# Attention statistics: VectorE aggregates them and GpSimd takes the power -1/2, ahead of its residual and weight work

## Chip, cores, metric

The kernel runs on one core of one Trainium2 chip. The metric is the device time of one execution in microseconds (us), as the median of repeated runs; lower is better.

## What is computed

Four stages in a row on x of shape (2, 2048, 256), each with a residual: a banded attention without softmax, a mixture of experts, a linear attention, and the mixture again. The change touches the first stage alone:

```python
def _layernorm(x, axis=-1, eps=1e-05):
    m = jnp.mean(x, axis=axis, keepdims=True)
    v = jnp.var(x, axis=axis, keepdims=True)
    return (x - m) / jnp.sqrt(v + eps)
...
qkv = x @ W_qkv + b_qkv
q, k, v = jnp.split(qkv, 3, axis=-1)
scores = jnp.einsum('bid,bjd->bij', q, k) / scale
scores = scores * _band_mask(T, ATTN_SPAN, x.dtype)[None, :, :]
out = jnp.einsum('bij,bjd->bid', scores, v)
return _layer_norm(out, ln_w, ln_b)
...
x = x + _L0_attn_a_ref(_layernorm(x, axis=-1), ...)
x = x + _L0_ffn_ref(_layernorm(x, axis=-1), ...)
```

## The kernel before

The 4096 rows of x are cut into 8 groups (`GROUPS`, called G in the stage) of 4 tiles (`GT`) of 128 rows. The function `attention` writes out each engine's program by hand, and the engines meet at semaphores. Every engine runs a loop over steps g = 0 to G + 2. An engine executes its instructions strictly in the order written: one that waits holds up all behind it on the same engine.

What the parts of step g do, by engine:

- **VectorE** (`block.vector`): `front(g+1)` (L482) normalises the input rows of the next group; `measure_x`, `measure_out`, `measure_residual` (L458, L464, L470) take raw statistics (BN_STATS) of input rows, attention outputs and residual rows into `st`; `moments_of` turns the statistics of up to 12 tiles at once into mean and reciprocal deviation with the helper `moments` (L176 to L192: 18 small instructions, most waiting for the one before, three Newton rounds among them); `shift_of_residual` (L487) writes a bias for ScalarE; `out_rows(g-2)` (L495) normalises the attention's output of group g-2 into `n_sb`; `take_v(g)` (L516) moves the v projection of group g out of PSUM; `masked` (L531 to L537) applies the band mask to the scores of group g-1; `left` (L523) makes the low part of the transposed rows. In the step after the last, `last_rows` (L503, L507) does the residual of the last group on VectorE.
- **TensorE** (`block.tensor`): `project(g)` (q, k and v, L243 to L248), `turn(g+1)` (transposes, L226), then for group g-1 `scores` (L673, L677) and `values` (L688, L689) of its four tiles, with `turn_1(g-3)` between, and `logits(g-3)` (L711) at the end.
- **ScalarE** (`block.scalar`): `take_q_k(g)`, `normalise_1(g-3)` (L408, waits for the shift), `copy_rows(g+1)` (L378), `round_weights(g, 0)` (L392), `take_out(g-1, 0)` and `(g-1, 1)` (L399), `take_turned(g-3)` (L417), `take_out(g-1, 2)` and `(g-1, 3)`, `round_weights(g, 1)`.
- **GpSimd** (`block.gpsimd`): `add_bias(g)` (L601), `left_of_weights(g-1)` (two instructions, L617), `residual(g-2)` (L606, L611, waits for `n_sb`).
- **SyncE** (`block.sync`): loads of x first; in step g `low_out(g-1)`, `row_out(g-3)` and `x_out(g-2)`.

Beside the attention the stage prepares the weights of the 8 experts (w1 and w2) for the mixture. The buffer `stage` has one place for w1 and one for w2. For expert e, in turn: SyncE loads both places (L237), ScalarE rounds them (`round_weights(e, 0)` and `(e, 1)` into `w1_hi`, `w2_hi`), GpSimd subtracts the rounded part in place (`left_of_weights(e)`), SyncE stores what is left (L335), and only then may the next expert's load write the place. SyncE's order in `low_out` is: store w1, store w2, load w1 of the next expert, load w2.

```python
def low_out(e):
    for p, w in ((0, w1), (1, w2)):
        sp.wait_ge(s_left, 2 * e + p + 1)
        sp.dma_start(low[p][e, :, :], stage[:, p, :]).then_inc(s_low[p], 16)
    if e < EXPERTS - 1:
        for p, w in ((0, w1), (1, w2)):
            sp.wait_ge(s_low[p], 16 * e + 16)
            stage_weights(sp, stage, p, w, e + 1, s_stage[p])
```

In `values(g, t)` TensorE waits until ScalarE has emptied the output bank used two tiles earlier (`s_os`).

Of the kernel before, what the change touches and what calls it, by code (L numbers as in the profile page):

```python
# [18 lines left out]
ALU = mybir.AluOpType  # L19
# [3 lines left out]
P = 128  # L23
# [4 lines left out]
GT = 4  # L28
# [3 lines left out]
LN_EPS = 1e-5  # L32
# [82 lines left out]
def _program(nc, ctx, x, w_qkv, bqkv_cols, b_qkv, ln_w, ln_b, wq_t, bq_cols, wk_t, b_k, wv_t, b_v, wo_t, b_o,  # L115
# [137 lines left out]
    def attention(logit):  # L253
        G = GROUPS
        with ExitStack() as c:
# [107 lines left out]
            def _(act):  # L363
# [37 lines left out]
                def normalise_1(g):  # L401

                    act.wait_ge(s_sh, g + 1)
                    if g >= 2:
                        act.wait_ge(s_rout[g % 2], 16 * (g // 2))
                        act.wait_ge(s_tt, g - 1)
                    for t in range(GT):
                        act.activation(rows1[:, g % 2, t, :], x_sb[:, g * GT + t, :], ACT.Identity,  # L408
                                       scale=rs[:, 2 * GT + t:2 * GT + t + 1], bias=shift[:, t:t + 1]).then_inc(s_rows1, 1)

                def take_turned(g):

# [34 lines left out]
            def _(dve):  # L447
# [21 lines left out]
                        dve.wait_ge(s_res, GT * g + t + 1)  # L469
                        steps.did(dve.bn_stats(st[:, 2 * GT + t, :], x_sb[:, g * GT + t, :]))  # L470

                def moments_of(lo, hi):

                    steps.wait()
                    moments(dve, steps, hi - lo, of=st, at=lo)

                def front(g):

                    if g >= 2:
                        dve.wait_ge(s_xt, g - 1)  # L480
                    for t in range(GT):
                        dve.tensor_scalar(rows[:, g % 2, t, :], x_sb[:, g * GT + t, :], mean[:, t:t + 1], rs[:, t:t + 1],  # L482
                                          ALU.subtract, ALU.mult).then_inc(s_rows, 1)

                def shift_of_residual():

                    dve.scalar_tensor_tensor(shift[:, :], mean[:, 2 * GT:3 * GT], -1.0, rs[:, 2 * GT:3 * GT],  # L487
                                             ALU.mult, ALU.mult).then_inc(s_sh, 1)

                def out_rows(g):  # L490

                    if g >= 1:
                        dve.wait_ge(s_res, GT * g)
                    for t in range(GT):
                        dve.tensor_scalar(n_sb[:, t, :], o_sb[:, g % 2, t, :], mean[:, GT + t:GT + t + 1], rs[:, GT + t:GT + t + 1],  # L495
                                          ALU.subtract, ALU.mult).then_inc(s_n, 1)

                def last_rows(g):

                    dve.wait_ge(s_res, GT * g)  # L500
                    dve.wait_ge(s_xb, g + 1)
                    for t in range(GT):
                        dve.scalar_tensor_tensor(n_sb[:, t, :], o_sb[:, g % 2, t, :], mean[:, GT + t:GT + t + 1], lw[:, :],  # L503
                                                 ALU.subtract, ALU.mult).then_inc(s_n, 1)
                    for t in range(GT):
                        dve.wait_ge(s_n, GT * g + t + 1)
                        dve.scalar_tensor_tensor(x_sb[:, g * GT + t, :], n_sb[:, t, :], rs[:, GT + t:GT + t + 1], x_sb[:, g * GT + t, :],  # L507
                                                 ALU.mult, ALU.add).then_inc(s_res, 1)

                def take_v(g):  # L510

                    if g >= 2:
                        dve.wait_ge(s_o, GT * (g - 1))
                    for h in range(2):
                        dve.wait_ge(s_v, 2 * g + h + 1)
                        dve.tensor_tensor(v_sb[:, g % 3, 2 * h:2 * h + 2, :], bank[4 + h][:, :].rearrange("p (t n) -> p t n", t=2),  # L516
                                          bv_sb[:, :].unsqueeze(1).to_broadcast([P, 2, D]), ALU.add).then_inc(s_vs, 1)
# [27 lines left out]
                                      bg_sb[:, :].unsqueeze(1).to_broadcast([P, GT, EXPERTS]), ALU.add).then_inc(s_lgs, 1)  # L545

                measure_x(0)
                moments_of(0, GT)
                front(0)
                dve.wait_ge(s_whi, 1)  # L550
                dve.tensor_tensor(w_lo[:, :, 0:2 * D], w_sb[:, :, 0:2 * D], w_hi[:, :, 0:2 * D].bitcast(F32), ALU.subtract).then_inc(s_wlo, 1)
# [4 lines left out]
                moments_of(0, GT)  # L556
                dve.wait_ge(s_cst, 16)
                dve.wait_ge(s_b, 16 * 7)
                for g in range(G + 3):
                    if g + 1 < G:  # L560
                        front(g + 1)
                    if g + 2 < G:
                        measure_x(g + 2)
                    if g >= 4:
                        keep_logits(g - 4)
                    if 2 <= g < G + 2:
                        measure_out(g - 2)
                    lo = 0 if g + 2 < G else GT if g < G + 2 else 2 * GT
                    hi = 3 * GT if g >= 3 else 2 * GT if g >= 2 else GT
                    if g >= 4:  # L570
                        dve.wait_ge(s_rows1, GT * (g - 3))
                    moments_of(lo, hi)
                    if g >= 3:
                        shift_of_residual()
                    if 2 <= g < G + 1:
                        out_rows(g - 2)
                    elif g == G + 1:
                        last_rows(g - 2)
                    if g < G:
                        take_v(g)  # L580
                    if 1 <= g <= G:
# [47 lines left out]
            def _(pe):  # L629
# [1126 lines left out]
```

## Time and profile before

| what | value |
|---|---|
| runs | 1036.57, 1038.27, 1038.51 us, median 1038.27 |
| profiled execution | 1036.16 us, its span in the trace 1034.4 us |
| mean granted TensorE clock | 0.907 of full speed |
| busy share of the span: PE, PEld, VectorE, ScalarE, GpSimd | 85%, 74%, 59%, 42%, 49% |
| attention stage | from 0 to about 205 us of the span |
| rest (mixture, linear attention, mixture) | from there to the end |

The profile is of one execution. Busy time is the time in which an engine has an instruction in work; PE is TensorE's matrix multiply, PEld its weight load, DVE is VectorE, ACT is ScalarE, POOL is GpSimd, SPq is SyncE's queue of DMA issues. A row's brackets give how long the engine had been idle and what ended the idle time. Merged rows (x2, x4) give the whole time from the first start to the last end. The granted clock is in parts of 2.4 GHz, so 0.50 is 1.2 GHz.

### The profile page before, as it was taken

The page shows a single profiled execution, that of the slowest core. Times are in us where ns is not written, and L with a number is a line of the kernel's source. Part 1 is how long each engine was busy: PE and PEld are TensorE (multiplying, and loading weights), DVE is VectorE, ACT ScalarE, POOL GpSimd, SP SyncE. Part 2 cuts the span into 40 slices and gives each one's busy share as a digit, 9 for nine tenths or more (in the row PEclk, how much of TensorE's full clock was granted, in tenths as well). Part 3 has the DMA queues.
Part 4 walks back from the last instruction along what each step waited for, and adds up shares of the span by engine and source line. Part 5 has one row for each costly group of instructions (what it writes and reads, how often), then busy time and mean ns, then how long its engine had stood idle before and what let it go on. Part 6 is the DMA issues. An engine that isn't in the chain of part 4 may idle for free. (4 is left out here: it accounts for less than half of the span.)

```text
span 1034.4 us, 20149 instructions
## 1 busy us (share of the span) xinstructions
PE 881.6 (85%) x5496; PEld 764.7 (74%) x5496; DVE 607.1 (59%) x1563; ACT 437.1 (42%) x859; POOL 506.0 (49%) x344
## 2 busy tenths in 40 slices
PE   5989997457999999999169996958379999999994
PEld 4789996325999999999157786954149999999993
DVE  7886754483555565655066655863636555565652
ACT  2445553222555555555023332304325555555552
POOL 1457563004777777786222320000025777777873
PEclk9999998556999999999679997989659999999997
DMA  9554452294444444454350000238943445444543
GB/s 309 201 167 160 164 183 103 63 359 140 73 74 78 80 74 74 73 83 64 73 152 20 0 0 1 82 122 264 332 178 64 73 75 78 79 76 77 82 71 36
DMA packets 85008, 115.26 MB, mean 111 GB/s; under 512 B 15344, under 2 KB 71280, under 8 KB 84400
## 3 DMA queue, kind: packets, MB, share of 16 engines
q0 software_dynamic: 27264, 37.82, 22.8%
q1 hardware_dynamic: 54976, 74.38, 21.2%
q10 hardware_dynamic: 2672, 1.85, 0.6%
q8 instruction: 51, 0.84, 0.3%
q14 instruction: 45, 0.37, 0.1%
HBM read 66.81 MB, written 47.22 MB: 110 GB/s over the span
## 5 line engine op out<-in xcount | busy, mean ns | idle before, releaser
L1128 POOL DMA_INDIRECT m_xg<-row_table,m_idx x142 | 159.3, 1122 | 275.3 <-POOLq L903 156.4
L1233 DVE TENSOR_TENSOR m_ht_lo<-m_ht,m_ht_hi 128x512 fp32r<-128x512 f32 x142 | 98.4, 693 | 147.6 <-ACT m_ht L1185 147.6
L1184 ACT ACTIVATE m_ht_hi<-bank 128x512 fp32r<-128x512 f32 x142 | 85.0, 599 | 207.7 <-PE bank L1281 207.7
L1135 POOL DMA_INDIRECT sum<-m_y_sc,m_idx x71 | 115.9, 1632 | 42.1 <-SPq L1157 19.2
L1135 POOL DMA_INDIRECT out_x<-m_y_sc,m_idx x71 | 113.5, 1599 | 42.7 <-SPq L1157 23.1
L243 PE MATMUL bank<-w_hi,m_ht_hi 128*128 x568 | 102.0, 301 | 1.5 <-ACT m_ht_hi L1184 1.5
L243 PE MATMUL bank<-w_hi,m_xt_hi 128*128 x284 | 102.2, 441 | 1.1 <-ACT m_xt_hi L1171 1.1
L1219 DVE TENSOR_TENSOR m_h<-bank,m_b 128x512 f32<-128x512 f32 x142 | 97.0, 683 | 5.6 <-PE bank L248 5.5
L1227 DVE TENSOR_TENSOR m_y<-bank,m_b 128x256 f32<-128x256 f32 x142 | 60.3, 424 | 57.9 <-PE bank L248 57.9
L248 PE MATMUL bank<-w_hi,m_ht_lo 128*128 x568 | 90.7, 281 | 0.0
L248 PE MATMUL bank<-w_hi,m_xt_lo 128*128 x284 | 90.3, 399 | 0.0
L245 PE MATMUL bank<-m_w_lo,m_ht_hi 128*128 x568 | 90.0, 280 | 0.0
L245 PE MATMUL bank<-m_w_lo,m_xt_hi 128*128 x284 | 89.7, 397 | 0.0
L1281 PE MATMUL bank<-cst,m_h 128*128 128x128 f32 x568 | 85.5, 273 | 1.0 <-DVE m_h L1219 1.0
L1185 ACT ACTIVATE m_ht<-bank 128x512 f32<-128x512 f32 x142 | 84.2, 593 | 0.0
L243 PEld LDWEIGHTS bank<-w_hi,m_ht_hi 128*128 128x128 f32 x568 | 76.6, 190 | 2.1 <-issue 1.9
L248 PEld LDWEIGHTS bank<-w_hi,m_ht_lo 128*128 128x128 f32 x568 | 76.8, 188 | 0.4
L245 PEld LDWEIGHTS bank<-m_w_lo,m_ht_hi 128*128 128x128 f32 x568 | 76.9, 188 | 0.0
L1171 ACT ACTIVATE m_xt_hi<-bank 128x256 fp32r<-128x256 f32 x142 | 54.7, 385 | 49.9 <-PE bank L1247 31.2
L1192 ACT ACTIVATE m_y_sc<-m_y,m_xg 128x256 f32<-128x256 f32 x142 | 72.5, 510 | 3.8 <-DVE m_y L1227 3.8
L1281 PEld LDWEIGHTS bank<-cst,m_h 128*128 128x128 f32 x568 | 65.1, 140 | 2.5 <-DVE m_h L1219 2.1
L1206 DVE TENSOR_TENSOR m_xt_lo<-bank,m_xt_hi 128x256 fp32r<-128x256 f32 x142 | 58.8, 414 | 10.4 <-ACT m_xt_hi L1171 10.3
(203 smaller groups left out, 1671.6 us busy)
## 6 DMA issues: line engine op xcount, KB each, us to landing
m_w_lo<-w_low SPq DMA_DIRECT2D x8, 2048.0 KB, 11.9
a_stage<-in_w SPq DMA_DIRECT2D x16, 512.0 KB, 4.1
w_low<-a_stage SPq DMA_DIRECT2D x16, 512.0 KB, 2.9
a_x_sb<-in_x SPq DMA_DIRECT2D x8, 512.0 KB, 9.4
sum<-a_x_sb SPq DMA_DIRECT2D x8, 512.0 KB, 2.9
row_table<-a_rows_sb SPq DMA_DIRECT2D x8, 512.0 KB, 3.3
m_b<-in_b SPq DMA_DIRECT2D x2, 2048.0 KB, 12.6
b_x_sb<-sum SPq DMA_DIRECT2D x8, 512.0 KB, 3.8
```

What stands on the lines that cost most here:

```text
L243: pe.matmul(to, hi(k), w_hi(k), start=(k == 0), stop=False)
L245: pe.matmul(to, hi(k), w_lo(k), start=False, stop=False)
L248: mm = pe.matmul(to, lo(k), w_hi(k), start=False, stop=(k == chunks - 1))
L1128: pool.indirect_dma_start(xg[s % RING][:, :], None, table, bass.IndirectOffsetOnAxis(idx[:, s:s + 1], 0)).then_inc(s_g[s % RING], 16)
L1135: pool.indirect_dma_start(total, bass.IndirectOffsetOnAxis(idx[:, s:s + 1], 0), y_sc[s % RING][:, :], None, compute_op=ALU.add).then_inc(s ...
L1184: act.activation(ht_hi[:, :, :], in_bank, ACT.Gelu).then_inc(f_ghi, 1)
L1185: act.activation(ht[:, :, :], in_bank, ACT.Gelu).then_inc(f_gelu, 1)
L1192: act.activation(y_sc[q][:, :], y_sb[:, :], ACT.Copy, scale=xg[q][:, ds(e + D, 1)]).then_inc(f_ys, 1)
L1219: dve.tensor_tensor(h_sb[:, :], bank[1][:, :], b1_sb[:, ds(now, 1), :].rearrange("p a n -> p (a n)"), ALU.add).then_inc(f_hb, 1)
L1227: dve.tensor_tensor(y_sb[:, :], bank[3][:, 0:D], b2_sb[:, ds(before, 1), :].rearrange("p a n -> p (a n)"), ALU.add).then_inc(f_yb, 1)
L1233: dve.tensor_tensor(ht_lo[:, :, :], ht[:, :, :], ht_hi[:, :, :].bitcast(F32), ALU.subtract).then_inc(f_glo, 1)
L1281: mm = pe.transpose(bank[2][:, k * P:(k + 1) * P], h_sb[:, k * P:(k + 1) * P], ident)
```

## The change

For each step VectorE no longer computes the reciprocal deviation. It runs one BN_AGGR per tile (mean and variance) and adds the epsilon to the variances of all tiles of the step (`variances`). GpSimd takes these to the power -1/2 in one instruction (`roots`), at the head of its step. VectorE waits for the result. The order is changed too: on VectorE `take_v(g)` now precedes `out_rows(g-2)` or `last_rows`, and `shift_of_residual` follows them; on GpSimd `residual(g-2)` now precedes `left_of_weights(g-1)`.

```diff
-                def moments_of(lo, hi):
+                def variances(lo, hi):
                     steps.wait()
-                    moments(dve, steps, hi - lo, of=st, at=lo)
+                    for i in range(lo, hi):
+                        steps.did(dve.bn_aggr(mean_var[:, i, :], st[:, i, :]))
+                    steps.wait()
+                    dve.tensor_scalar(var_eps[:, lo:hi], mean_var[:, lo:hi, 1], LN_EPS, None, ALU.add).then_inc(s_var, 1)
...
                 measure_x(0)
-                moments_of(0, GT)
+                variances(0, GT)
+                dve.wait_ge(s_rsq, 1)
                 front(0)
...
                 for g in range(G + 3):
                     if g + 1 < G:
+                        dve.wait_ge(s_rsq, g + 2)
                         front(g + 1)
...
-                    moments_of(lo, hi)
-                    if g >= 3:
-                        shift_of_residual()
+                    variances(*span(g))
+                    if g < G:
+                        take_v(g)
+                    if g >= 2:
+                        dve.wait_ge(s_rsq, g + 3)
                     if 2 <= g < G + 1:
                         out_rows(g - 2)
                     elif g == G + 1:
                         last_rows(g - 2)
-                    if g < G:
-                        take_v(g)
+                    if g >= 3:
+                        shift_of_residual()
...
             @block.gpsimd
             def _(pool):
-                pool.wait_ge(s_b, 16 * 7)
+                pool.memset(minus_half[:, :], -0.5).then_inc(s_power, 1)
+                pool.wait_ge(s_power, 1)
+                def roots(n, lo, hi):
+                    pool.wait_ge(s_var, n + 1)
+                    pool.tensor_tensor(rsq[:, lo:hi], var_eps[:, lo:hi], minus_half[:, lo:hi], ALU.pow).then_inc(s_rsq, 1)
...
-                for g in range(G + 1):
+                roots(0, 0, GT)
+                roots(1, 0, GT)
+                pool.wait_ge(s_b, 16 * 7)
+                for g in range(G + 3):
+                    roots(g + 2, *span(g))
                     if g < G:
                         add_bias(g)
+                    if 2 <= g <= G:
+                        residual(g - 2)
                     if 1 <= g <= EXPERTS:
                         left_of_weights(g - 1)
-                    if g >= 2:
-                        residual(g - 2)
```

The readers of the mean and the reciprocal deviation (L408, L482, L487, L495, L503, L507) read the new tiles instead.

The first place is GpSimd's program in step 3. Before (L601 is `add_bias`, L617 `left_of_weights`, L606 and L611 `residual`; in brackets the semaphores waited for):

```order
L601 TENSOR_TENSOR a_x_sb<-a_x_sb,lb 128x1024 [waits a_rows]
L617 TENSOR_TENSOR a_stage<-a_stage,w_hi 128x1024 [waits a_weights_rounded] x2
L606 TENSOR_TENSOR n_sb<-n_sb,lw 128x1024 [waits a_out_used]
L611 TENSOR_TENSOR a_x_sb<-a_x_sb,n_sb 128x1024 [waits a_x_and_bias,a_out_scaled]
L601 TENSOR_TENSOR a_x_sb<-a_x_sb,lb 128x1024 [waits a_rows]
```

The same step of the changed kernel (L616 is `roots`, L622 `add_bias`, L627 and L632 `residual`, L638 `left_of_weights`):

```order
L616 TENSOR_TENSOR a_rsqrt<-a_var_eps,a_minus_half 128x12 [waits a_variances]
L622 TENSOR_TENSOR a_x_sb<-a_x_sb,lb 128x1024 [waits a_rows]
L627 TENSOR_TENSOR n_sb<-n_sb,lw 128x1024 [waits a_out_used]
L632 TENSOR_TENSOR a_x_sb<-a_x_sb,n_sb 128x1024 [waits a_x_and_bias,a_out_scaled]
L638 TENSOR_TENSOR a_stage<-a_stage,w_hi 128x1024 [waits a_weights_rounded] x2
L616 TENSOR_TENSOR a_rsqrt<-a_var_eps,a_minus_half 128x12 [waits a_variances]
```

The two weight instructions have moved from ahead of the two residual ones to behind them, and a power that waits for VectorE's variances stands at the head of each step.

The second place is VectorE's program in step 4 of the changed kernel, from the raw statistics of the outputs (L469) to the masks (L547; L481 and L483 are `variances`, L529 `take_v`, L508 `out_rows`, L500 the shift):

```order
L469 BN_STATS a_st<-o_sb 128x6 [waits a_out] x4
L481 BN_AGGR a_mean_var<-a_st 128x2 [waits a_dve_steps,a_rows1]
L481 BN_AGGR a_mean_var<-a_st 128x2 x11
L483 TENSOR_SCALAR a_var_eps<-a_mean_var 128x12 [waits a_dve_steps]
L529 TENSOR_TENSOR v_sb<-bank,bv_sb 128x512 [waits a_v_psum,a_out_psum]
L529 TENSOR_TENSOR v_sb<-bank,bv_sb 128x512 [waits a_v_psum]
L508 TENSOR_SCALAR n_sb<-o_sb,a_mean_var,a_rsqrt 128x256 [waits a_residual,a_rsqrts_ready]
L508 TENSOR_SCALAR n_sb<-o_sb,a_mean_var,a_rsqrt 128x256 x3
L500 SCALAR_TENSOR_TENSOR a_shift<-a_mean_var,a_rsqrt 128x4
L547 TENSOR_TENSOR sc<-bank,cst 128x128 [waits a_scores_psum]
```

Before, 18 small instructions, the shift and `out_rows` stood here ahead of `take_v`; now `out_rows` stands behind both instructions of `take_v`, which wait for TensorE's v projection of the same step.

## Rows read from the trace of the kernel before

**Rows 1.** Busy time of each engine in step 5 of the attention (columns in its head line).

```profile
core 0: us, PE busy (x) PEld busy (x) DVE busy (x) ACT busy (x) POOL busy (x), PEclk, DMA share, GB/s
105.58:124.48 18.90, 18.90 (x130) 17.39 (x130) 13.33 (x49) 10.32 (x18) 11.81 (x6) 1.00 0.49 168
```

**Rows 2.** Timeline, start (columns: start us, length us, engine, line, operation, count, [idle]).

```profile
4.69 1.41 DVE L458 BATCH_NORM_STATS2 a_st<-a_x_sb 128x6 f32<-128x256 f32 x4 [2.86 <-DMA a_x_sb<-in_x]
9.19 1.38 DVE L482 TENSOR_SCALAR a_rows_sb<-a_x_sb,mean,rs 128x256 f32<-128x256 f32 x4
...
29.05 0.70 PE L243 MATMUL bank<-a_xn_hi,a_w_hi 128*128 128x512 f32 x2 [2.55 <-DVE a_xn_lo L523]
```

**Rows 3.** PE's timeline at step 3's wait.

```profile
77.09 0.74 PE L688 MATMUL bank<-v_sb,sc 128*128 128x256 f32 x2 [2.76 <-DVE sc L537]
```

**Rows 4.** PE's timeline at step 8's wait, and the granted clock (PEclk) after it.

```profile
168.56 1.22 PE L688 MATMUL bank<-v_sb,sc 128*128 128x256 f32 x2 [5.16 <-DVE sc L537]
...
168.00:170.00 2.00, 1.44 (x3) 1.18 (x4) 0.77 (x4) 0.99 (x3) 1.75 (x1) 0.50 0.02 7
170.00:172.00 2.00, 2.00 (x10) 1.91 (x9) 0.00 (x0) 0.38 (x1) 1.87 (x2) 0.50 0.76 255
172.00:174.00 2.00, 2.00 (x11) 1.72 (x11) 0.36 (x1) 0.22 (x1) 1.07 (x1) 0.70 0.00 0
```

**Rows 5.** Timeline of GpSimd, steps 2, 4 and 5.

```profile
62.59 4.78 POOL L617 TENSOR_TENSOR a_stage<-a_stage,w_hi 128x1024 fp32r<-128x1024 f32 x2
...
105.54 2.41 POOL L617 TENSOR_TENSOR a_stage<-a_stage,w_hi 128x1024 fp32r<-128x1024 f32 x1 [2.01 <-ACT w_hi L392]
112.91 2.39 POOL L606 TENSOR_TENSOR n_sb<-n_sb,lw 128x1024 f32<-128x1024 f32 x1 [4.96 <-DVE n_sb L495]
115.43 2.38 POOL L611 TENSOR_TENSOR a_x_sb<-a_x_sb,n_sb 128x1024 f32<-128x1024 f32 x1
```

**Rows 6.** SyncE's queue in step 5, and the load's line among the DMA issues there.

```profile
108.36 2.91 SPq L237 DMA_DIRECT2D a_stage<-in_w  x2
...
a_stage<-in_w SPq DMA_DIRECT2D x6, 512.0 KB, 4.1
```

**Rows 7.** Timeline of ScalarE, step 5.

```profile
116.04 1.06 ACT L392 ACTIVATE w_hi<-a_stage 128x1024 fp32r<-128x1024 f32 x1
117.79 0.38 ACT L399 ACTIVATE o_sb<-bank 128x256 f32<-128x256 f32 x1 [0.69 <-PE bank L689]
```

**Rows 8.** Timeline of PE, steps 2, 5 and 8.

```profile
46.80 0.81 PE L243 MATMUL bank<-a_xn_hi,a_w_hi 128*128 128x512 f32 x2
...
105.58 0.71 PE L243 MATMUL bank<-a_xn_hi,a_w_hi 128*128 128x512 f32 x2
...
114.00 1.04 PE L226 MATMUL bank<-cst,a_rows_sb 128*128 128x128 f32 x8
...
121.00 0.65 PE L688 MATMUL bank<-v_sb,sc 128*128 128x256 f32 x2
...
122.78 1.85 PE L711 MATMUL bank<-wg_sb,a_turned 128*128 128x8 f32 x16
...
161.42 0.69 PE L673 MATMUL bank<-q_t,k_t 128*128 128x128 f32 x4
```

**Rows 9.** Timeline of VectorE, step 5.

```profile
111.45 1.38 DVE L495 TENSOR_SCALAR n_sb<-o_sb,mean,rs 128x256 f32<-128x256 f32 x4
...
114.20 0.69 DVE L516 TENSOR_TENSOR v_sb<-bank,bv_sb 128x512 f32<-128x512 f32 x1 [0.68 <-PE bank L248]
```

**Rows 10.** The end of the attention: timeline of VectorE.

```profile
185.34 1.67 DVE L507 SCALAR_TENSOR_TENSOR a_x_sb<-n_sb,rs,a_x_sb 128x256 f32<-128x256 f32 x4
...
192.85 0.15 DVE L176 TENSOR_TENSOR ra<-a_st 128x4 f32<-128x4 f32 x1
...
195.90 0.16 DVE L487 SCALAR_TENSOR_TENSOR a_shift<-mean,rs 128x4 f32<-128x4 f32 x1
```

**Rows 11.** VectorE's timeline beside the weight pair at 62.59.

```profile
63.30 4.88 DVE L482 TENSOR_SCALAR a_rows_sb<-a_x_sb,mean,rs 128x256 f32<-128x256 f32 x4
```

More of the change, by code:

```diff
@@ L280, in attention @@
             shift = sb("a_shift", [P, GT], c=c)
+            mean_var = sb("a_mean_var", [P, 3 * GT, 2], c=c)
+            var_eps = sb("a_var_eps", [P, 3 * GT], c=c)
+            rsq = sb("a_rsqrt", [P, 3 * GT], c=c)
+            minus_half = sb("a_minus_half", [P, 3 * GT], c=c)
             s_x = [sem(f"a_x{g}") for g in range(G)]
@@ L290, in attention @@
             s_dve = sem("a_dve_steps")
+            s_power, s_var, s_rsq = sem("a_exponent"), sem("a_variances"), sem("a_rsqrts_ready")
             s_rows = sem("a_rows")
@@ L408, in normalise_1 @@
                         act.activation(rows1[:, g % 2, t, :], x_sb[:, g * GT + t, :], ACT.Identity,
-                                       scale=rs[:, 2 * GT + t:2 * GT + t + 1], bias=shift[:, t:t + 1]).then_inc(s_rows1, 1)
+                                       scale=rsq[:, 2 * GT + t:2 * GT + t + 1], bias=shift[:, t:t + 1]).then_inc(s_rows1, 1)
                 def take_turned(g):
@@ L470, in measure_residual, with span @@
                         steps.did(dve.bn_stats(st[:, 2 * GT + t, :], x_sb[:, g * GT + t, :]))
-                def moments_of(lo, hi):
+                def variances(lo, hi):
                     steps.wait()
-                    moments(dve, steps, hi - lo, of=st, at=lo)
+                    for i in range(lo, hi):
+                        steps.did(dve.bn_aggr(mean_var[:, i, :], st[:, i, :]))
+                    steps.wait()
+                    dve.tensor_scalar(var_eps[:, lo:hi], mean_var[:, lo:hi, 1], LN_EPS, None, ALU.add).then_inc(s_var, 1)
+                def span(g):
+                    return (0 if g + 2 < G else GT if g < G + 2 else 2 * GT,
+                            3 * GT if g >= 3 else 2 * GT if g >= 2 else GT)
                 def front(g):
@@ L481, in front @@
                     for t in range(GT):
-                        dve.tensor_scalar(rows[:, g % 2, t, :], x_sb[:, g * GT + t, :], mean[:, t:t + 1], rs[:, t:t + 1],
+                        dve.tensor_scalar(rows[:, g % 2, t, :], x_sb[:, g * GT + t, :], mean_var[:, t, 0:1], rsq[:, t:t + 1],
                                           ALU.subtract, ALU.mult).then_inc(s_rows, 1)
                 def shift_of_residual():
-                    dve.scalar_tensor_tensor(shift[:, :], mean[:, 2 * GT:3 * GT], -1.0, rs[:, 2 * GT:3 * GT],
+                    dve.scalar_tensor_tensor(shift[:, :], mean_var[:, 2 * GT:3 * GT, 0], -1.0, rsq[:, 2 * GT:3 * GT],
                                              ALU.mult, ALU.mult).then_inc(s_sh, 1)
@@ L494, in out_rows @@
                     for t in range(GT):
-                        dve.tensor_scalar(n_sb[:, t, :], o_sb[:, g % 2, t, :], mean[:, GT + t:GT + t + 1], rs[:, GT + t:GT + t + 1],
+                        dve.tensor_scalar(n_sb[:, t, :], o_sb[:, g % 2, t, :], mean_var[:, GT + t, 0:1], rsq[:, GT + t:GT + t + 1],
                                           ALU.subtract, ALU.mult).then_inc(s_n, 1)
@@ L502, in last_rows @@
                     for t in range(GT):
-                        dve.scalar_tensor_tensor(n_sb[:, t, :], o_sb[:, g % 2, t, :], mean[:, GT + t:GT + t + 1], lw[:, :],
+                        dve.scalar_tensor_tensor(n_sb[:, t, :], o_sb[:, g % 2, t, :], mean_var[:, GT + t, 0:1], lw[:, :],
                                                  ALU.subtract, ALU.mult).then_inc(s_n, 1)
@@ L506, in last_rows @@
                         dve.wait_ge(s_n, GT * g + t + 1)
-                        dve.scalar_tensor_tensor(x_sb[:, g * GT + t, :], n_sb[:, t, :], rs[:, GT + t:GT + t + 1], x_sb[:, g * GT + t, :],
+                        dve.scalar_tensor_tensor(x_sb[:, g * GT + t, :], n_sb[:, t, :], rsq[:, GT + t:GT + t + 1], x_sb[:, g * GT + t, :],
                                                  ALU.mult, ALU.add).then_inc(s_res, 1)
@@ L555, in _ @@
                 measure_x(1)
-                moments_of(0, GT)
+                variances(0, GT)
                 dve.wait_ge(s_cst, 16)
@@ L567, in _ @@
                         measure_out(g - 2)
-                    lo = 0 if g + 2 < G else GT if g < G + 2 else 2 * GT
-                    hi = 3 * GT if g >= 3 else 2 * GT if g >= 2 else GT
                     if g >= 4:
                         dve.wait_ge(s_rows1, GT * (g - 3))
-                    moments_of(lo, hi)
-                    if g >= 3:
-                        shift_of_residual()
+                    variances(*span(g))
[3 more added lines that the diff above has]
+                        dve.wait_ge(s_rsq, g + 3)
                     if 2 <= g < G + 1:
@@ L618, in left_of_weights, with span @@
                                            ALU.subtract).then_inc(s_left, 1)
-                for g in range(G + 1):
+                def span(g):
+                    return (0 if g + 2 < G else GT if g < G + 2 else 2 * GT,
+                            3 * GT if g >= 3 else 2 * GT if g >= 2 else GT)
+                roots(0, 0, GT)
[3 more added lines that the diff above has]
+                    roots(g + 2, *span(g))
                     if g < G:
                         add_bias(g)
+                    if 2 <= g <= G:
+                        residual(g - 2)
                     if 1 <= g <= EXPERTS:
                         left_of_weights(g - 1)
-                    if g >= 2:
-                        residual(g - 2)
             @block.tensor
```

## Prediction

> **What bounds the kernel now.** I read the busy shares of the page first (TensorE 85% of the span, GpSimd and VectorE about half), then cut the first 205 us, where the whole change lies, into the steps of the loop. The view of busy time by stretch shows step 5, from 105.58 to 124.48 us: PE is busy for all of its 18.90 us at full clock, VectorE for 13.33, GpSimd for 11.81 [rows 1]. So in steps 4 to 7 TensorE is the bound, and a shorter VectorE buys nothing there. It can buy something only where PE waits for it: at the start and step 1 [rows 2], in step 3 [rows 3], in step 8 [rows 4] and after it.
>
> Next I asked what else in a step hangs on the instructions that the change moves. The timelines of GpSimd, ScalarE and SyncE answer it. GpSimd's second weight instruction runs at 105.54 and ends at 107.95 [rows 5]; SyncE then issues the two loads of the next expert from 108.36, each landing after 4.1 us [rows 6]; ScalarE rounds the first at 116.04 and only then empties an output bank, at 117.79 [rows 7]. The load was there at 108.36 + 4.1 = 112.5, so ScalarE waited for nothing: 3.6 us were to spare. The reader should see the loop behind it: round of expert g-1, left of g-1, store, load of g, round of expert g. It passes the single buffer `stage` once a step.
>
> **The change, part by part.**
>
> *The order on GpSimd decides.* `round_weights(g, 0)` stands in ScalarE's step g ahead of `take_out(g-1, 0)`, and it needs `left_of_weights(g-1)`. Before, that stood ahead of `residual(g-2)`, so it ran in the gap in which GpSimd waits 4.96 us for `n_sb` [rows 5]. Now it stands behind `residual(g-2)`, which needs `out_rows(g-2)`, which now stands behind `take_v(g)`, which needs TensorE's v projection of step g. And `values(g-1, 2)` on TensorE needs `take_out(g-1, 0)`, after which come the logits and the next step's projections. The chain closes on itself once a step. Its length, from the start of `project(g)`:
>
> - projections q, k, v: 105.58 to 114.00, 8.42 us [rows 8]
> - v out of PSUM: 114.00 to 114.20 + 0.69, 0.89 us [rows 9]
> - `out_rows`: 1.38 us [rows 9]
> - `residual`: from 112.83 (111.45 + 1.38) to 117.81 (115.43 + 2.38), 4.98 us [rows 5, 9]
> - both weight instructions: 4.78 us, the pair at 62.59 [rows 5]; both, since the next load is issued after both stores
> - SyncE up to the load: 107.95 to 108.36, 0.41 us [rows 5, 6]; the load lands: 4.1 us [rows 6]
> - rounding 1.06 and a hop of 0.1: 1.16 us; output bank emptied 0.38 and a hop: 0.5 us [rows 7]
> - `values` of tiles 2 and 3: 121.00 to 122.78, 1.78 us; logits: 122.78 to 124.48, 1.70 us [rows 1, 8]
>
> The sum is 8.42 + 0.89 + 1.38 + 4.98 + 4.78 + 0.41 + 4.1 + 1.16 + 0.5 + 1.78 + 1.70 = 30.1 us against 18.90 us now: ScalarE stands still for some 11 us, and TensorE for nearly as long, as it runs dry after the scores of tile 3.
>
> *The clock.* In step 8 PE idled 5.16 us, and after it the granted clock was 0.50 (the 1.2 GHz level) until some time in 172 to 174 us [rows 4]. The lost part is 0.5 x 1.44 (from 168.56 to 170) + 0.5 x 2 + 0.3 x 2 = 2.3 us. The new wait is longer, and what runs behind it on PE is all on the chain, so I add 2.3: a step of 32.4 us. The bounds are 0 (the clock doesn't fall) and half speed for all 11.9 us of matmuls on the chain (a loss of 11.9).
>
> The load of expert g waits in this way in steps 2 to 7: six steps. Before, they took from 46.80 to 161.42, 114.6 us [rows 8]. Now 6 x 32.4, less the logits of step 2, which has none (1.7): 192.7 us. **This costs 78.1 us.** The 2.76 us wait of step 3 [rows 3] lies inside the 114.6 and is gone with it.
>
> *Statistics.* The 18 small instructions go; per tile a BN_AGGR comes, which no row shows. Its nearest rows are a small VectorE instruction (0.15 us, [rows 10]; they overlap to about 0.1) and BN_STATS (1.41 us for four, 0.35 each, [rows 2]): 12 of them cost 1.2 to 4.2 us. I take 0.1 each, as both read a few elements. The power on GpSimd isn't shown either: between 0.1 us, below the small VectorE instruction, and 2.4 us, a whole L617 of 1024 elements [rows 5]; I take 0.5, since it has 12 elements. In steps 2 to 7 neither is on the chain: the output statistics can begin at the end of the logits, and `take_v` ends 8.42 + 0.89 = 9.3 us later, while logits out, BN_STATS, aggregation, epsilon, power and hops need 0.3 + 1.4 + 1.2 + 0.3 + 0.5 + 0.2 = 3.9 us. Only both upper bounds together (8.8) would use up that cover.
>
> *Where they are exposed.* At the start: statistics end at 6.10 and `front(0)` starts at 9.19 [rows 2]; now 6.10 + 0.4 + 0.3 + 0.5 + 0.2 = 7.5, so 1.7 us earlier. In step 1 VectorE is free sooner for `left(1)`, which ended PE's 2.55 us wait at 29.05 [rows 2]; I put that at another 0.6, and PE starts at 29.05 - 1.7 - 0.6 = 26.8. But the first expert's `left` now stands behind the power of step 1: 26.8 + front 1.4 + statistics 1.4 + aggregation, epsilon, power, hops 1.4 = 31.0; + `add_bias` 2.4 + 4.8 + 0.4 + 4.1 + 1.2 + 0.5 = 44.4, and `values` 1.8 more: step 2 starts at 46.2, only **0.6 us** ahead of 46.80. At the end: in the last step the moments and the shift start at 192.85 and 195.90 [rows 10], 3.05 us that become 1.4: **1.6 us** gained. The same gain in steps 8 and 9 is handed back, since the shift now follows `last_rows`, two groups of which one takes 1.67 [rows 10].
>
> *A lock.* VectorE's four L482 took 4.88 us beside GpSimd's pair at 62.59, against 1.38 at 9.19, while the pair took 4.78, no more than twice 2.39 [rows 2, 5, 11]. Now the pair meets the next `front` in every step. VectorE pays up to 3.5 us under ScalarE's stall, with no effect on the chain; I take nothing for GpSimd, as the pair showed no loss. If VectorE's four ran between the two halves of the pair and held GpSimd up instead, that would be 1.38 us on the chain in six steps, 8.3 us more, 1120 instead of 1112. By the Trainium skill (SBUF — State Buffer, Who interferes with whom) the two engines share one pair of ports, and the instruction that starts first keeps it whole, so either may block the other. VectorE's delay agrees with that rule; that GpSimd waits, no row of this case shows.
>
> **The sum.** 78.1 - 0.6 - 1.6 = 75.9. The profiled execution took 1036.16 us, which is 2.1 under the median of 1038.27: 1036.2 + 75.9 = 1112. The other stages have the same instructions; I add nothing there.
>
> **The rivals.**
>
> *The clock doesn't fall, or recovers at once.* For it: after PE's idle of 2.76 us the first two matmuls took 0.74 us together, against 1.22 in step 8 [rows 3, 4]. Against: step 8, with a wait shorter than the one expected. Six steps without 2.3: 1098.
>
> *The clock stays at its low level through the chain.* Each step then loses 11.9 instead of 2.3: 58 us more, 1170. Against it: in step 8 it was back within some 5 us of work.
>
> *The weight loop doesn't bind* (the other side). If what is left of expert g-1 were subtracted and the next load landed by 116.04 in each step, ScalarE would never wait, TensorE would stay the bound, and only the gains would remain: 2.2 us before step 1, 2.76 and some 1.7 of low clock in step 3, some 1.7 in step 8, 1.6 at the end: 10 us, 1026. It decides at `left` ending by 116.04 - 4.1 - 0.4 = 111.5, which needs `take_v` some 11 us before the projections end; only if the order that the chain rests on didn't hold in the machine could that be.
>
> *The detour alone.* With the weight loop slack, the later shift (behind `take_v` and `out_rows`, 114.9 + 1.4 + 0.2) would push `normalise_1`, `copy_rows` and `left(g+1)` to some 120.6, past PE's `turn_1`, which stands 1.7 us ahead of the values at 121.00 [rows 8]: 1.3 us in five steps, which eat most of those 10 us: 1033 to 1037, no change.
>
> **How the numbers follow.** The chain follows from the order alone, and its terms are measured: 0.92 for the forecast, the full clock (0.15) among it; 0.03 for the low clock throughout, 0.03 for the loop that doesn't bind, 0.02 for the detour alone. The range runs from full clock and 1 us less in each step (1112 - 13.8 - 6, 1092) to the lock on the chain and 1 us more in each step (1112 + 8.3 + 6, 1126); I give 1090 to 1127. About 0.2% (2 us) is what a measurement of this kernel can tell from no change: slower 0.95, within it 0.02, faster 0.03.
>
> **What would show it.** Right: steps 2 to 7 last 31 to 34 us each on PE; ScalarE's rounding of w1 waits about 11 us for a load, SyncE's stores wait for GpSimd, GpSimd runs `residual` and the weight pair back to back; PE waits 9 to 10 us before `values` of tile 2, and its granted clock falls to 0.50 there. The statistics take under 2 us a step on VectorE, but nothing comes of it. Wrong: rounding without a wait, steps of 19 us, a power of several us on GpSimd, or a gap between residual and weight instructions.

## The result, and the profile after

The changed kernel took 1121.91 us (median of 4 runs, 1115.46 to 1123.39) against 1037.42 us (the three runs of the table and a fourth): a ratio of 1.081, 95% interval 1.0758 to 1.0863. It is slower by some 84 us, all but about 4 of them in the attention stage. The profiled execution took 1122.06 us, its span is 1120.3 us.

The view of waits, over the first 300 us of the changed kernel (columns: who waited for whom: us in total, times, longest):

```profile
ACT w_hi L397 <- DMA a_stage<-in_w: 73.3, 7, 14.3
PE bank L718 <- ACT o_sb L404: 61.1, 7, 11.6
```

Neither wait is in the kernel before. ScalarE stands 73.3 us for the experts' loads, and TensorE 61.1 us for the output banks that ScalarE empties late. The seven waits are one in step 1 (3.4 us on ScalarE, 0.7 on TensorE) and one in each of steps 2 to 7. Step 5 shows it in full. The timeline of PE, from one `project` to the next:

```profile
143.56 0.71 PE L243 MATMUL bank<-a_xn_hi,a_w_hi 128*128 128x512 f32 x2
...
151.99 1.03 PE L226 MATMUL bank<-cst,a_rows_sb 128*128 128x128 f32 x8
...
158.26 1.06 PE L226 MATMUL bank<-cst,a_rows_sb 128*128 128x128 f32 x8 [0.75 <-DVE a_xn_lo L536]
159.16 0.61 PE L703 MATMUL bank<-q_t,k_t 128*128 128x128 f32 x4
159.61 0.56 PE L707 MATMUL bank<-q_t,k_t 128*128 128x64 f32 x4
169.64 1.19 PE L718 MATMUL bank<-v_sb,sc 128*128 128x256 f32 x2 [9.48 <-ACT o_sb L404]
...
174.62 0.71 PE L243 MATMUL bank<-a_xn_hi,a_w_hi 128*128 128x512 f32 x2
```

The step lasts from 143.56 to 174.62, 31.06 us, where it lasted 18.90 [rows 1]. TensorE does the same work up to the scores of tile 3 (159.61), then idles for 9.48 us, and the 1.19 us of the next pair of matmuls against 0.65 [rows 8] show the low clock. The same step on ScalarE:

```profile
156.26 1.06 ACT L383 ACTIVATE a_xn_hi<-bank 128x512 fp32r<-128x512 f32 x2
168.17 1.06 ACT L397 ACTIVATE w_hi<-a_stage 128x1024 fp32r<-128x1024 f32 x1 [10.85 <-DMA a_stage<-in_w]
169.13 0.64 ACT L404 ACTIVATE o_sb<-bank 128x256 f32<-128x256 f32 x2
```

L397 is `round_weights(g, 0)`, the L392 of [rows 7]. It now waits 10.85 us for its load, and the output bank is emptied right behind it. Why the load is late stands in GpSimd's and SyncE's timelines:

```profile
146.55 2.28 POOL L616 TENSOR_TENSOR a_rsqrt<-a_var_eps,a_minus_half 128x12 f32<-128x12 f32 x1 [14.36 <-DVE a_var_eps L483]
148.80 2.42 POOL L622 TENSOR_TENSOR a_x_sb<-a_x_sb,lb 128x1024 f32<-128x1024 f32 x1
154.25 2.36 POOL L627 TENSOR_TENSOR n_sb<-n_sb,lw 128x1024 f32<-128x1024 f32 x1 [3.04 <-DVE n_sb L508]
156.75 2.36 POOL L632 TENSOR_TENSOR a_x_sb<-a_x_sb,n_sb 128x1024 f32<-128x1024 f32 x1
159.08 4.64 POOL L638 TENSOR_TENSOR a_stage<-a_stage,w_hi 128x1024 fp32r<-128x1024 f32 x2
```

```profile
161.44 2.64 SPq L340 DMA_DIRECT2D w_low<-a_stage  x2
164.12 2.91 SPq L237 DMA_DIRECT2D a_stage<-in_w  x2
```

After the power (146.55) and `add_bias` (148.80), GpSimd waits 3.04 us for `n_sb`, runs `residual` and then, with no gap, the weight pair up to 163.72; SyncE issues the load at 164.12, and it is there for 168.17. Before, the last of this work ended at 107.95 in a step begun at 105.58 [rows 5]; now it ends 20 us into the step. VectorE's part:

```profile
145.35 0.91 DVE L481 BATCH_NORM_AGGREGATE a_mean_var<-a_st 128x2 f32<-128x6 f32 x12
146.29 0.17 DVE L483 TENSOR_SCALAR a_var_eps<-a_mean_var 128x12 f32<-128x12 f32 x1
...
152.19 0.69 DVE L529 TENSOR_TENSOR v_sb<-bank,bv_sb 128x512 f32<-128x512 f32 x1 [0.68 <-PE bank L248]
152.80 1.38 DVE L508 TENSOR_SCALAR n_sb<-o_sb,a_mean_var,a_rsqrt 128x256 f32<-128x256 f32 x4
154.08 0.16 DVE L500 SCALAR_TENSOR_TENSOR a_shift<-a_mean_var,a_rsqrt 128x4 f32<-128x4 f32 x1
...
161.86 2.98 DVE L495 TENSOR_SCALAR a_rows_sb<-a_x_sb,a_mean_var,a_rsqrt 128x256 f32<-128x256 f32 x4
```

`take_v` (152.19) waits for the projections and `out_rows` (152.80) follows it, as forecast. BN_AGGR of 12 tiles takes 0.91 us and the addition 0.17, where 18 instructions took over 3 us [rows 10]. VectorE was busy for 579.2 us instead of 607.1, and the kernel gained nothing by it. The next `front` (161.86) took 2.98 us instead of 1.38, beside the weight pair.

### The profile page after: what moved, and what is told of

Its sections match the earlier page's. It is cut to its first block and busy times, and to the rows that moved or that the text cites. A ratio compares the mean times of both kernels' runs of the same rounds, so it can differ in the third digit from the quotient of the medians.

```text
span 1120.3 us, 20049 instructions
## 1 busy us (share of the span) xinstructions
PE 901.9 (81%) x5496; PEld 779.6 (70%) x5496; DVE 579.2 (52%) x1438; ACT 436.2 (39%) x859; POOL 526.9 (47%) x358
## 5 line engine op out<-in xcount | busy, mean ns | idle before, releaser
L1158 POOL DMA_INDIRECT m_xg<-row_table,m_idx x142 | 155.0, 1091 | 254.1 <-POOLq L933 157.6
L1165 POOL DMA_INDIRECT out_x<-m_y_sc,m_idx x71 | 119.8, 1687 | 43.6 <-SPq L1187 22.1
L616 POOL TENSOR_TENSOR a_rsqrt<-a_var_eps,a_minus_half 128x4 f32<-128x4 f32 (+2 forms) x13 | 20.2, 1551 | 139.0 <-DVE a_var_eps L483 139.0
L718 PE MATMUL bank<-v_sb,sc 128*128 128x256 f32 x64 | 27.8, 525 | 66.1 <-ACT o_sb L404 61.1
```

Source lines behind the costliest of these rows:

```text
L1158: pool.indirect_dma_start(xg[s % RING][:, :], None, table, bass.IndirectOffsetOnAxis(idx[:, s:s + 1], 0)).then_inc(s_g[s % RING], 16)
L1165: pool.indirect_dma_start(total, bass.IndirectOffsetOnAxis(idx[:, s:s + 1], 0), y_sc[s % RING][:, :], None, compute_op=ALU.add).then_inc(s ...
```

## The experiments

Each kernel differs from the kernel before or from the changed one by the order of a few calls. Theory 1 is that of the prediction: the weights' single buffer closes a loop over the step. The rival, theory 2, is that the power on GpSimd and the hand-over between the engines cost the time.

**The order without the statistics** (order_only): the kernel before, both reorderings of the change, moments kept on VectorE.

```diff
                     moments_of(lo, hi)
-                    if g >= 3:
-                        shift_of_residual()
+                    if g < G:
+                        take_v(g)
                     if 2 <= g < G + 1:
                         out_rows(g - 2)
                     elif g == G + 1:
                         last_rows(g - 2)
-                    if g < G:
-                        take_v(g)
+                    if g >= 3:
+                        shift_of_residual()
...
-                    if 1 <= g <= EXPERTS:
-                        left_of_weights(g - 1)
                     if g >= 2:
                         residual(g - 2)
+                    if 1 <= g <= EXPERTS:
+                        left_of_weights(g - 1)
```

> The kernel before with only the two reorderings (on GpSimd residual(g-2) ahead of left_of_weights(g-1); on VectorE take_v(g) ahead of out_rows(g-2), the shift last); statistics stay on VectorE, no power on GpSimd. Theory 1 (the weight loop closes over one step through the order): the chain holds neither statistics nor power, so steps 2 to 7 last as long as in the changed kernel, 31 to 36 us, and the time is the changed kernel's within 1%: 1110 to 1125 us. Theory 2 (the power on GpSimd, 1.0 to 2.3 us each, and the hand-over to and from it are what costs): without them no more than the detour remains, 1036 to 1045 us.

Measured: 1125.75 us, ratio 1.0839 (1.0800 to 1.0879), which overlaps the changed kernel's interval. Its waits, from 40 to 290 us:

```profile
ACT w_hi L392 <- DMA a_stage<-in_w: 70.5, 6, 14.1
PE bank L688 <- ACT o_sb L399: 61.0, 6, 11.4
```

The same two waits at nearly the same size, with no power and no BN_AGGR in the stage. Theory 2 falls: the order alone makes a slowdown of this size.

**Each order alone.** On GpSimd (gpsimd_order_only), the second hunk above by itself:

> The kernel before with residual(g-2) ahead of left_of_weights(g-1) on GpSimd, nothing else: out_rows still ahead of take_v, statistics on VectorE. Theory 1: the loop closes through the moments instead of the projections: from the end of the logits statistics 1.7, moments and shift 3.3, out_rows 1.4, residual 4.9, weights 4.6, issue and load 4.5, round and output 1.5, values and logits 3.5 = 25.4 us, and 2 to 6 with low clock: 28 to 30 us a step, 1088 us, 1078 to 1100. If the late take_v were a needed part of the loop: 1040 us.

Measured: 1086.94 us, ratio 1.0461 (1.0426 to 1.0497), inside the range: steps 3 to 7 last 27.2 to 28.6 us, where 28 to 30 were expected. PE's timeline shows the wait of the changed kernel, shorter (4.0 to 8.1 us in steps 2 to 7; two of the six):

```profile
179.51 1.19 PE L688 MATMUL bank<-v_sb,sc 128*128 128x256 f32 x2 [6.41 <-ACT o_sb L399]
...
206.78 1.19 PE L688 MATMUL bank<-v_sb,sc 128*128 128x256 f32 x2 [7.39 <-ACT o_sb L399]
```

On VectorE (vector_order_only), the first hunk by itself:

> The kernel before with take_v(g) ahead of out_rows(g-2) and the shift last on VectorE, nothing else. Theory 1: the weight loop stays open; only the detour of 1 us a step in steps 3 to 7 and a shift that comes after last_rows (3.2 us): 1046 us, 1041 to 1050; no wait of ScalarE for a load.

Measured: 1050.54 us, ratio 1.0099 (1.0068 to 1.0131), just above the range. ScalarE waited for no load. PE's timeline has the detour as a 0.74 us wait ahead of L226, and two waits for the masks:

```profile
79.12 1.22 PE L688 MATMUL bank<-v_sb,sc 128*128 128x256 f32 x2 [4.61 <-DVE sc L537]
...
104.71 1.06 PE L226 MATMUL bank<-cst,a_rows_sb 128*128 128x128 f32 x8 [0.74 <-DVE a_xn_lo L523]
...
122.75 1.19 PE L688 MATMUL bank<-v_sb,sc 128*128 128x256 f32 x2 [1.61 <-DVE sc L537]
```

The wait at 122.75 and the low clock behind it weren't expected: they lengthened step 5 from 19.9 to 22.4 us, in a profiled execution that was the slowest of the six (1055.12 us). VectorE's timeline has the cause:

```profile
108.31 5.10 DVE L482 TENSOR_SCALAR a_rows_sb<-a_x_sb,mean,rs 128x256 f32<-128x256 f32 x4
```

`front` met GpSimd's weight pair (107.84 to 112.62) and took 5.10 us instead of 1.37 in the step before. The moments, `out_rows` and the masks stand behind it: `out_rows` began 11.0 us into the step (120.91) instead of 9.2 (99.25 in step 4).

So GpSimd's order alone costs some 48 us, VectorE's alone some 12, and together they cost 87, more than the sum. With both, the loop also holds the projections: steps 3 to 7 of order_only last 31 to 35 us, against 27 to 29 with GpSimd's order alone.

**The weights in other places of GpSimd's step**, with the changed statistics. In weights_before_residual they go back between `add_bias` and `residual`:

```diff
                     roots(g + 2, *span(g))
                     if g < G:
                         add_bias(g)
-                    if 2 <= g <= G:
-                        residual(g - 2)
                     if 1 <= g <= EXPERTS:
                         left_of_weights(g - 1)
+                    if 2 <= g <= G:
+                        residual(g - 2)
```

> The changed kernel with left_of_weights(g-1) back ahead of residual(g-2) on GpSimd, but still behind the power and add_bias. Theory 1: the loop is shorter but still closed, now through the power: from the end of the logits 3.0 us of statistics, power 1.7 to 2.3, add_bias 2.4, weights 4.6, issue and load 4.5, round and output 1.5, values and logits 3.5 = 21.2 to 21.8 us a step, up to 1.7 more with low clock, against 18.9: about 14 us over the kernel before, 1045 to 1060 us; ScalarE's rounding waits 5 to 7 us for a load. Theory 2 (the place of the power and the port shared with VectorE cost, not the order of the weights): 1110 us and more, as nothing of that changes.

Measured: 1064.69 us, ratio 1.0248 (1.0210 to 1.0285), 5 us over the range. Theory 2, with 1110 us, is out. But the mechanism that theory 1 expected here wasn't what cost the time, so that its number came near is in part luck: ScalarE waited only 14.0 us in all for loads (0.65 in step 4), and steps 4 and 5 still lasted 24.0 us. VectorE's and GpSimd's timelines of step 4 show another chain that I hadn't counted:

```profile
99.80 0.69 DVE L529 TENSOR_TENSOR v_sb<-bank,bv_sb 128x512 f32<-128x512 f32 x1 [0.68 <-PE bank L248]
100.41 4.69 DVE L508 TENSOR_SCALAR n_sb<-o_sb,a_mean_var,a_rsqrt 128x256 f32<-128x256 f32 x4
```

```profile
94.98 2.28 POOL L616 TENSOR_TENSOR a_rsqrt<-a_var_eps,a_minus_half 128x12 f32<-128x12 f32 x1 [9.86 <-DVE a_var_eps L483]
97.22 2.42 POOL L622 TENSOR_TENSOR a_x_sb<-a_x_sb,lb 128x1024 f32<-128x1024 f32 x1
99.60 4.70 POOL L638 TENSOR_TENSOR a_stage<-a_stage,w_hi 128x1024 fp32r<-128x1024 f32 x2
105.17 2.36 POOL L627 TENSOR_TENSOR n_sb<-n_sb,lw 128x1024 f32<-128x1024 f32 x1 [0.87 <-DVE n_sb L508]
```

`out_rows` (100.41) took 4.69 us instead of 1.38: it ran into the weight pair, which holds GpSimd from 99.60 to 104.30, and ended 0.80 us after it. The masks stand behind it, and PE waited 3.2 us for them; some 1.9 us more went at a low clock, at which the next scores (L703) took 1.06 us instead of 0.61. This is the lock of [rows 5, 11] on the path. By the Trainium skill (SBUF — State Buffer, Who interferes with whom), `tensor_scalar` on VectorE can take the pair of ports that it shares with GpSimd, and whichever instruction is issued first then blocks the other for its whole length. The trace agrees: the longest of the four `out_rows` took 2.43 us, and one weight instruction takes 2.4. The prediction had counted the lock on `front` as free, and priced it only in the other direction.

In weights_first the weights stand at the head of the step, ahead of the power, and VectorE's order stays the changed one:

```diff
+                    if 1 <= g <= EXPERTS:
+                        left_of_weights(g - 1)
                     roots(g + 2, *span(g))
                     if g < G:
                         add_bias(g)
                     if 2 <= g <= G:
                         residual(g - 2)
-                    if 1 <= g <= EXPERTS:
-                        left_of_weights(g - 1)
```

> The changed kernel with left_of_weights(g-1) at the head of GpSimd's step, ahead of the power; VectorE's order stays the changed one. Theory 1: the loads land long before ScalarE wants them, the loop is open, TensorE is the bound again; what remains are the detour through take_v (0.75 us a step in steps 3 to 7), the gain in step 3 (4 us) and at the start (1.2 us), and a tail 1 us longer: 1036 us, 1031 to 1041. ScalarE's rounding waits for no load. Theory 2: 1100 us and more.

Measured: 1041.95 us, ratio 1.0033 (1.0007 to 1.0059), 1 us over the range. The loop is open (ScalarE waited 0.5 us for loads), and 80 of the 84 us are gone by moving one call. The expected gain in step 3 didn't come: PE waited 3.70 us there instead of 2.76. VectorE's timeline shows the lock twice:

```profile
61.01 4.24 DVE L495 TENSOR_SCALAR a_rows_sb<-a_x_sb,a_mean_var,a_rsqrt 128x256 f32<-128x256 f32 x4
...
71.40 3.39 DVE L508 TENSOR_SCALAR n_sb<-o_sb,a_mean_var,a_rsqrt 128x256 f32<-128x256 f32 x4 [1.20 <-POOL a_rsqrt L616]
```

`front` ran beside the weight pair (59.60 to 64.44), and `out_rows` beside `add_bias` (71.33 to 73.67), which the power had released together with it; each takes 1.38 us when free. In steps 4 to 6 the detour is left: 19.9 us a step instead of 18.9.

In weights_first_out_rows_first VectorE's order is the old one as well. Against the kernel before there are then the statistics, and `left_of_weights` ahead of `add_bias` instead of behind it:

```diff
                     variances(*span(g))
-                    if g < G:
-                        take_v(g)
                     if g >= 2:
                         dve.wait_ge(s_rsq, g + 3)
+                    if g >= 3:
+                        shift_of_residual()
                     if 2 <= g < G + 1:
                         out_rows(g - 2)
                     elif g == G + 1:
                         last_rows(g - 2)
-                    if g >= 3:
-                        shift_of_residual()
+                    if g < G:
+                        take_v(g)
```

> As weights_first, and on VectorE shift and out_rows (or last_rows) ahead of take_v again, so that of the change only BN_AGGR and the power remain. Theory 1: no detour; gains at the start 1.2 us, in step 3 4 us, in the last three steps 2.4 us: 1030 us, 1026 to 1034. Theory 3 (the saved VectorE time is worth nothing anywhere): 1037 us, same as before.

Measured: 1032.88 us, ratio 0.9945 (0.9924 to 0.9965), in the range and faster than both kernels. TensorE's first matmul of the mixture comes at 202.56 instead of 207.96, so 5.4 of the 6 us are in the attention. BN_AGGR and the power are worth about that, once they are put where they hold nothing up; what of it comes from the place of `left_of_weights` isn't told apart, as no run has the statistics in the exact order of before. Steps 4 and 5 lasted 19.25 us, though, longer than the 18.90 of [rows 1]. GpSimd and VectorE in step 4:

```profile
87.17 2.28 POOL L616 TENSOR_TENSOR a_rsqrt<-a_var_eps,a_minus_half 128x12 f32<-128x12 f32 x1 [1.39 <-DVE a_var_eps L483]
89.42 2.42 POOL L622 TENSOR_TENSOR a_x_sb<-a_x_sb,lb 128x1024 f32<-128x1024 f32 x1
```

```profile
86.92 0.17 DVE L483 TENSOR_SCALAR a_var_eps<-a_mean_var 128x12 f32<-128x12 f32 x1
89.48 2.38 DVE L500 SCALAR_TENSOR_TENSOR a_shift<-a_mean_var,a_rsqrt 128x4 f32<-128x4 f32 x1 [2.39 <-POOL a_rsqrt L616]
91.79 1.37 DVE L508 TENSOR_SCALAR n_sb<-o_sb,a_mean_var,a_rsqrt 128x256 f32<-128x256 f32 x4
```

VectorE waits 2.39 us for the power, and then the shift, four elements wide, takes 2.38 us instead of 0.16: the power also released `add_bias` (89.42 to 91.84), and the shift ended 0.02 us after it.

**`add_bias` out of the way** (bias_last), and then the power cut in two as well (bias_last_power_split):

```diff
                     roots(g + 2, *span(g))
-                    if g < G:
-                        add_bias(g)
                     if 2 <= g <= G:
                         residual(g - 2)
+                    if g < G:
+                        add_bias(g)
```

> As weights_first_out_rows_first, with add_bias(g) behind residual(g-2) on GpSimd. Theory 4 (in that kernel the power releases GpSimd's add_bias and VectorE's shift at once, and the shift then waits for add_bias to end, 2.3 us instead of 0.16): the shift takes 0.16 us, steps 4 and 5 fall from 19.25 to 18.9 us, PE's wait of 1.7 us in step 3 goes with its low clock: 4 to 5 us less, 1028 us, 1025 to 1031. If the long shift is a record's artefact or off the path: 1033 us, as that kernel.

Measured: 1030.83 us, ratio 0.9925 (0.9902 to 0.9948). VectorE's timeline:

```profile
60.83 4.46 DVE L495 TENSOR_SCALAR a_rows_sb<-a_x_sb,a_mean_var,a_rsqrt 128x256 f32<-128x256 f32 x4
...
89.94 0.16 DVE L500 SCALAR_TENSOR_TENSOR a_shift<-a_mean_var,a_rsqrt 128x4 f32<-128x4 f32 x1 [2.39 <-POOL a_rsqrt L616]
```

The shift takes 0.16 us and steps 4 and 5 last 18.93 us, as theory 4 had it. So the long shift was no artefact: with `add_bias` elsewhere it is gone. The wait of step 3 didn't go: there `front` (60.83) met GpSimd's weight instructions and took 4.46 us, and PE waited 2.62 us. The two effects cancel in the profiled executions, where the mixture begins at 202.45 instead of 202.56. The intervals of the two kernels overlap, so the 2 us between their medians aren't shown to be a gain, and that the number lies in the range is partly luck.

The power in two parts (VectorE's waits count them accordingly, not shown):

```diff
                     pool.wait_ge(s_var, n + 1)
-                    pool.tensor_tensor(rsq[:, lo:hi], var_eps[:, lo:hi], minus_half[:, lo:hi], ALU.pow).then_inc(s_rsq, 1)
+                    cuts = [(lo, hi)] if lo or hi == GT else [(GT, hi), (0, GT)]
+                    for i, (at, to) in enumerate(cuts):
+                        pool.tensor_tensor(rsq[:, at:to], var_eps[:, at:to], minus_half[:, at:to],
+                                           ALU.pow).then_inc(s_rsq, 2 if len(cuts) == 1 else 1)
```

> As bias_last, with the power of the output and residual rows (8 columns, 1.65 us) ahead of that of the input rows (4 columns, 1.0 us) instead of one of 12 columns (2.28 us). The shift and out_rows come 0.6 us sooner in steps 3 to 5: at most 2 us, likely none, as TensorE is the bound there: 1027 us, 1024 to 1031.

Measured: 1028.37 us, ratio 0.9895 (0.9866 to 0.9925), the fastest of all and in the range. VectorE's timeline, `front` of steps 3 and 5:

```profile
60.53 1.39 DVE L495 TENSOR_SCALAR a_rows_sb<-a_x_sb,a_mean_var,a_rsqrt 128x256 f32<-128x256 f32 x4
...
96.84 4.90 DVE L495 TENSOR_SCALAR a_rows_sb<-a_x_sb,a_mean_var,a_rsqrt 128x256 f32<-128x256 f32 x4
```

In step 3 PE had no wait: `residual` began 1.3 us sooner than in bias_last (51.29 instead of 52.57), the weight instructions came sooner with it, and `front` ran mostly in the gap between them (60.81 to 62.07). Step 3 took 19.0 us instead of 23.3. In step 5 `front` met the pair, PE waited 0.80 us, and the step took 19.9 us instead of 18.9. The mixture begins at 199.23, 3.2 us sooner than in bias_last: the gain came in step 3, by where the lock fell, and not in steps 4 and 5. Whether every execution is like the profiled one isn't shown.

## Why the prediction was right

The forecast was 1112 us in a range of 1090 to 1127, slower at 0.95; measured were 1121.9. The chain, its place and its cause were as written, and the runs that cut it (weights_first) or rebuilt it without the statistics (order_only) confirm it. Steps 2 to 7 lasted 29.6 to 34.4 us; ScalarE's waits for loads were 10.9 to 11.7 us in steps 3 to 7 and 14.3 in step 2, and TensorE's 9.5 to 11.6, a little over the 9 to 10 named. Between the profiled executions lie 85.9 us, and the sum had 75.9. Of the 10.0 that it lacks 3.0 are in steps 2 to 7, 0.3 ahead of them, 2.7 at the end of the attention and 4.0 behind it. By the steps:

- *The chain.* Steps 2 to 7 took from 46.50 to 242.15, 195.6 us, for a forecast of 192.7; before, 114.6. The low clock took 19.8 of these (below), so the chain itself took 175.8 against 178.9: its terms held within 2%. That it was 3 us shorter than thought hid half of the miss in the clock.
- *The clock.* This term was mis-sized. The loss was put at 2.3 us in each of six steps, 13.8 in all. The view of busy time by stretch, from the end of each of the six waits (PEclk is the third column from the right):

```profile
core 0: us, PE busy (x) PEld busy (x) DVE busy (x) ACT busy (x) POOL busy (x), PEclk, DMA share, GB/s
72.95:88.00 15.05, 15.05 (x81) 13.30 (x82) 5.67 (x27) 5.16 (x10) 5.30 (x3) 0.86 0.13 45
102.98:118.00 15.02, 15.02 (x52) 12.69 (x53) 2.64 (x18) 5.09 (x10) 4.65 (x2) 0.61 0.23 80
138.26:153.00 14.74, 14.74 (x82) 13.06 (x83) 4.09 (x21) 5.58 (x10) 4.67 (x2) 0.88 0.24 83
169.64:184.00 14.36, 14.36 (x81) 12.79 (x82) 3.76 (x17) 5.58 (x10) 4.04 (x2) 0.90 0.24 84
200.90:216.00 15.10, 15.10 (x48) 12.69 (x49) 2.32 (x14) 4.88 (x9) 4.02 (x2) 0.58 0.23 80
236.49:248.00 11.51, 7.64 (x40) 6.79 (x40) 3.77 (x20) 2.82 (x6) 1.65 (x1) 0.80 0.31 110
```

The lost part is the length of the stretch times one less PEclk: 2.1, 5.9, 1.8, 1.4, 6.3 and 2.3 us, together 19.8 (of the last stretch, which reaches into step 8, some 0.1 lies there). In two of the six steps the clock stayed at the 1.2 GHz level for some 12 us, in the other four for 3 to 4.5. In order_only it was again the waits of steps 3 and 6 that the long stretches followed (PEclk 0.60 and 0.59 over 15 us, against 0.84 to 0.90 behind those of steps 2, 4 and 5). What sets them apart stays open; no run was made for it.

- *The price of the power.* The prediction takes BN_AGGR and the power on GpSimd as not shown. The rows ahead of it don't show them, but the trace of the kernel before does: its linear attention uses both, and the view of instruction groups lists them:

```profile
L1447 POOL TENSOR_TENSOR b_rsqrt<-b_var_eps,b_minus_half 128x4 f32<-128x4 f32 x8 | 8.2, 1020 | 69.0 <-DVE b_var_eps L1472 69.0
...
L1470 DVE BATCH_NORM_AGGREGATE b_mean_var<-st 128x2 f32<-128x6 f32 x32 | 3.0, 153 | 0.0
```

Reading the groups of the whole trace, not of the attention alone, would have given 1.02 us for 4 columns. I took 0.5; measured in the changed kernel were 1.0, 1.65 and 2.28 us for 4, 8 and 12. It changed nothing in steps 2 to 7: in step 5 the power ended at 148.83 (146.55 + 2.28), 4.0 us before `out_rows` began. It did where it is exposed:

- *Start and end.* Step 2 began at 46.50, 0.3 us early instead of 0.6. From the start of step 8 to the last logits the kernel before took 39.95 us (161.42 to 201.37), the changed one 41.07 (242.15 to 283.22): 1.1 us lost where 1.6 were to be gained. The last step gained 1.4 of the 1.6. That the gain of steps 8 and 9 just pays for the later shift is the term that was wrong. Step 8 gained 0.15 us. In step 9 the statistics with a power of 1.65 us were 0.6 us shorter (2.61 instead of 3.24), and the shift behind `last_rows` came 3.2 us later for it: 2.6 us lost.
- *The lock.* It cost nothing on the chain of the changed kernel, as the sum had it: the weight pair took 4.64 us, `front` paid. That it can sit on another path was not among the rivals, and weights_before_residual, weights_first, bias_last and vector_order_only showed it there.
- *The rest.* Behind the last logits the two profiled executions differ by 4.0 us (833.0 against 837.1), with the same instructions. From the first matmul of the mixture on, the profiled executions of the other kernels also differ by some 6 us (826.7 in bias_last_power_split, 832.6 in bias_last), and the kernel before ranged from 1033.7 to 1044.0 us over the runs beside the experiments. So I read nothing in it.

The rivals: the clock recovering at once (1098) and staying low throughout (1170) are both out, though two steps lay between. The argument for the first was weak: behind the 2.76 us wait of step 3 in the kernel before, the granted clock was 0.50 from 78 to 80 us and 0.74 from 80 to 82, which the prediction itself counts as 1.7 us two rivals later. The detour alone, at 1033 to 1037 us, is what weights_first tests, in which the weight loop is slack: 1041.95 us, more than that price, in part because the gain in step 3 was lost to the lock. The gains alone, at 1026 us, come nearest in bias_last_power_split, at 1028, but that kernel has another order on both engines.

## What to carry to other kernels

Before moving a call on one engine, follow the buffer that it frees: a single buffer passed round from queue to queue once a step is a loop, and it costs nothing only while it is shorter than the step. A link that stands behind work of the same step adds that work to its length: here 30 us against 18.9. Put work that others wait for a step later ahead of work that waits itself. And when one result releases a long GpSimd instruction and a short VectorE one at the same moment, let the GpSimd one come later, or the short one lasts as long as the long one: here the shift went from 2.38 to 0.16 us and the step from 19.25 to 18.93. Look then for where else VectorE meets long GpSimd instructions, as a small shift in time moves the lock from one step to another.

## What the runs showed of the hardware

The power on GpSimd costs by the column: 1.0, 1.65 and 2.28 us for 4, 8 and 12 columns of 128 rows, some 0.16 us each, where a subtraction of 1024 columns takes 2.4 us. BN_AGGR takes 0.91 us for 12 tiles. A shift of 128x4 elements took 2.38 us beside GpSimd's `add_bias` and 0.16 without it; four instructions of 128x256 (`front`, `out_rows`) took 3.0 to 5.5 us beside GpSimd's instructions of 1024 columns and 1.38 without them, while the weight pair beside them took 4.6 to 4.8 us, twice the 2.4 of one. After waits of much the same length, 9.5 to 9.7 us in steps 3 to 6 of the changed kernel, the low clock lasted some 3 to 4 us twice and some 12 us twice.
